# Reciprocal row sums of a two-layer attention kernel: through a DRAM row instead of matmuls, middle loop written out

## The chip, the cores and the metric

The kernel runs on one core of one Trainium2 chip. The metric is the device time of one execution in microseconds (us); a time given for a kernel is the median of its runs.

## What is computed

The input is `x`, 8 images of 128 channels by 1024 pixels. Two attention layers follow each other. Cut to what matters:

```python
# layer 0, for every image; N = 1024, C = 128
theta, phi, g = (conv1x1(x, w, b) for w, b in ...)         # [C, N] each
attn = softmax(theta.T @ phi, axis=-1)                     # [N, N]
y = (attn @ g.T).reshape(C, 32, 32)                        # plain reshape of [N, C]
z = (1 - w) * x + w * conv1x1(y, wz_w, wz_b)
# layer 1
q, k, v = Wq @ z + bq, Wk @ z + bk, Wv @ z + bv            # 16, 16 and 128 channels
att = softmax(q.T @ k / 4, axis=-1)                        # [N, N]
out = gamma * (v @ att.T)                                  # [C, N]
result = Wf @ concat(out, z) + bf
```

All is fp32. In the kernel, wide products are made of two rounded parts (`_hi`, `_lo`) and three matmuls.

## The kernel before

Pixels are cut into halves of 512 queries. A block is (layer, image b, half h): four units of 128 queries by 1024 keys, 32 blocks and 128 units in all. The list `BLOCKS` alternates a block of layer 0 for image i with a block of layer 1 for image i-2 or i-1; at the end five blocks of layer 1 follow each other. Every engine runs through the same list of steps, one unit a step. In step k:

- TensorE makes the scores of unit k into PSUM (`unit_scores`, six matmuls in layer 0, two in layer 1), small groups, one chunk of values of an earlier block (`value_chunk`, L525 to L527, six matmuls into `accum`), more small groups, and then the eight transposes of the probabilities of unit k-1 (`unit_transposes`, L501), which wait for the exponential of that unit.
- VectorE takes the maximum of unit k's scores (L757) and the low part of the transposed probabilities of unit k-2 (L767). ScalarE makes their high part (L646) and the exponential of unit k-1 with its row sums (L637; the last record of it is the read of the accumulator).
- GpSimd splits operands into high and low parts and adds `f_part` to the result in `o_sb` (L952). SyncE issues nearly all DMAs, in one queue and in the order of the steps.

Small groups (projections, the turn of y, z, q and k, values, and `r`) all go through one PSUM bank, `misc`, one after the other. `_schedule()` says by hand in which step each stands, ahead of the value chunk (0) or behind it (1). Steps 20 to 99 are a loop: five trips of 16 steps (`engine.Fori`), with k here the first step of a trip; the steps ahead of it and behind it are written out. Waits inside the loop compare semaphores with registers that hold the trip's number.

The part in question is the scale of layer 1. VectorE makes the reciprocals of a block's row sums as `r_inv`, 128 queries on the partitions and 4 columns (L848, in step 4 gb + 5 for block number gb). The output of layer 1 has channels on the partitions and queries along the row, so the 512 reciprocals are wanted as one row in all 128 partitions, `r_rows`. To get it, GpSimd splits `r_inv` into two parts (L870, L939) and multiplies each with an identity, 128x512 (L943), and TensorE multiplies a matrix of ones with both (the `r` group, L572 and L573), which puts the row into every partition of `misc`. ScalarE copies it into `r_rows` (L687), and VectorE multiplies `accum` with it into `o_sb` in step 4 gb + 10 (L832), on which GpSimd's sum and the store follow. There are 16 such blocks; the last is handled apart (L839), since its result lies in the PSUM of the scores.

Of the kernel before, what the change touches and what calls it, by code (L numbers as in the profile page):

```python
# [65 lines left out]
def _schedule():  # L66
    at = {k: ([], []) for k in range(LAST_STEP)}

    def put(k, when, *groups):
        at[k][when].extend(groups)  # L70

    for n in range(4):
        put(n, 1, ("g", 0, n))
    put(5, 0, ("theta", 1, 0))
    put(5, 1, ("theta", 1, 1))
    put(6, 1, ("phi", 1, 0))
    put(7, 0, ("phi", 1, 1))
# [12 lines left out]
    put(16, 0, ("theta", 2, 0))  # L90
    put(16, 1, ("v", 0, 0))
    put(17, 0, ("theta", 2, 1))
    put(17, 1, ("v", 0, 1))
    put(18, 0, ("phi", 2, 0))
    put(18, 1, ("v", 0, 2))
    put(19, 0, ("phi", 2, 1))
    put(19, 1, ("v", 0, 3))
    for i in range(2, B):
        k = LOOP_FROM + PERIOD * (i - 2)
        put(k, 0, ("y", i - 1, 0))  # L100
        put(k, 1, ("f", i - 2, 1))
        put(k + 1, 0, ("g", i, 0))
        put(k + 1, 1, ("z", i - 1, 0))
        put(k + 2, 0, ("g", i, 1))
        put(k + 2, 1, ("y", i - 1, 1))
        put(k + 3, 0, ("g", i, 2))
        put(k + 3, 1, ("g", i, 3))
        put(k + 4, 1, ("z", i - 1, 1))
        put(k + 5, 0, ("r", i - 2, 0))
        if i == B - 1:  # L110
            continue
        put(k + 6, 1, ("f", i - 1, 0))
        put(k + 7, 1, ("qk", i - 1, 0))
        put(k + 9, 1, ("qk", i - 1, 1))
        put(k + 11, 0, ("theta", i + 1, 0))
        put(k + 11, 1, ("r", i - 2, 1))
        put(k + 12, 0, ("theta", i + 1, 1))
        put(k + 13, 0, ("phi", i + 1, 0))
        put(k + 14, 0, ("phi", i + 1, 1))
        put(k + 8, 1, ("v", i - 1, 0))  # L120
        put(k + 10, 1, ("v", i - 1, 1))
        put(k + 14, 1, ("v", i - 1, 2))
        put(k + 15, 1, ("v", i - 1, 3))
    t = LOOP_FROM + PERIOD * (B - 3)
    put(t + 6, 1, ("f", B - 2, 0))
    put(t + 7, 1, ("qk", B - 2, 0))
    put(t + 8, 1, ("qk", B - 2, 1))
    put(t + 10, 1, ("y", B - 1, 0))
    put(t + 11, 0, ("v", B - 2, 0))
    put(t + 11, 1, ("v", B - 2, 1))  # L130
    put(t + 12, 0, ("z", B - 1, 0))
    put(t + 12, 1, ("v", B - 2, 2))
    put(t + 13, 0, ("f", B - 2, 1))
    put(t + 13, 1, ("v", B - 2, 3))
    put(t + 14, 1, ("y", B - 1, 1))
    put(t + 15, 1, ("qk", B - 1, 0))
    put(t + 16, 1, ("r", B - 3, 1))
    put(t + 17, 0, ("z", B - 1, 1))
    put(t + 17, 1, ("f", B - 1, 0))
    put(t + 18, 1, ("qk", B - 1, 1))  # L140
    put(t + 19, 1, ("r", B - 2, 0))
    for n in range(4):
        put(t + 20 + n, 1, ("v", B - 1, n))
    put(t + 24, 1, ("r", B - 2, 1))
    put(t + 25, 1, ("f", B - 1, 1))
    put(t + 27, 1, ("r", B - 1, 0))
    put(t + 30, 1, ("r", B - 1, 1))
    return at

# [30 lines left out]
SPLIT_COLS = 5 * P  # L180


def build(nc, x, x_tiles, weights_t, columns, qk_bias, g_bias, gates, out):
    f32, f32r = mybir.dt.float32, mybir.dt.float32r
    ALU, ACT, AX = mybir.AluOpType, mybir.ActivationFunctionType, mybir.AxisListType

    with ExitStack() as ctx:
        def sb(name, shape, dt=f32):
            return ctx.enter_context(nc.sbuf_tensor(name, shape, dt))
# [50 lines left out]
        r_lo = sb("r_lo", [P, TPB])  # L240
        diag_hi = sb("diag_hi", [P, HALF], f32r)
        diag_lo = sb("diag_lo", [P, HALF], f32r)
        r_rows = sb("r_rows", [P, HALF])
        ut = sb("ut", [P, 2, HALF])
        y_full = sb("y_full", [P, HALF])
        y_hi = sb("y_hi", [P, HALF], f32r)
# [81 lines left out]
        z_split = sem("z_split")  # L328
        last_scaled = sem("last_scaled")
        out_ready = sem("out_ready")  # L330
        stored = [sem("stored_0"), sem("stored_1")]


# [11 lines left out]

        def groups(group, it):
            n = ORDER[group]
            if not isinstance(it, int) and n < LOOP_GROUPS:
                kind, b, h = group
                n = max(n, ORDER[kind, b + 1, h] - GROUPS_PER_PERIOD)  # L350
            return n + 1 + GROUPS_PER_PERIOD * it
# [13 lines left out]
        def f(ap):  # L365
            return ap.bitcast(f32)

        def steps(engine, emit):

            for k in range(LOOP_FROM):  # L370
                emit(k, 0)
            with engine.Fori(0, LOOP_TRIPS) as it:
                for k in range(LOOP_FROM, LOOP_FROM + PERIOD):
                    emit(k, it)
            for k in range(LOOP_TO, LAST_STEP):
                emit(k, 0)

# [41 lines left out]
        def _(sp):  # L419
# [8 lines left out]
            def emit(k, it):  # L428
# [12 lines left out]
                for kind, b, h in SCHEDULE[k][0] + SCHEDULE[k][1]:  # L441
                    if kind == "qk":
                        keys = k_of(b)
                        sp.wait_ge(qk_hi_ready, halves(b, h, it, 2))
                        sp.dma_start(f(keys[ROW:2 * ROW, cols(h)]), f(keys[0:ROW, cols(h)])).then_inc(k_copied[h], 16)
                gb = drained_block(k)
                if gb is not None and BLOCKS[gb][0] == 1:
                    _, b, h = BLOCKS[gb]
# [13 lines left out]
        def _(pe):  # L462
# [67 lines left out]
            def small(group, it):  # L530
# [35 lines left out]
                elif kind == "f":  # L566
                    last = three(misc[:, :], w_hi[:, W_F2:W_F2 + P], w_lo[:, W_F2:W_F2 + P],
                                 z_hi[:, cols(h)], z_lo[:, cols(h)])
                elif kind == "r":

                    pe.wait_ge(diag_ready, 2 * out_count(block_index(1, b, h), it))
                    nc.tensor.matmul(misc[:, :], ones_r[:, :], diag_hi[:, :], start=True, stop=False)  # L572
                    last = nc.tensor.matmul(misc[:, :], ones_r[:, :], diag_lo[:, :], start=False, stop=True)  # L573
                else:

                    pe.wait_ge(consts_ready, 3)
                    nc.tensor.matmul(misc[:, 0:P], w_all[:, W_V:W_V + P], w_all[:, W_F1:W_F1 + P], start=True, stop=True)
                    last = nc.tensor.matmul(misc[:, P:P + 1], w_all[:, W_F1:W_F1 + P], col[:, 3:4],
                                            start=True, stop=True)
# [36 lines left out]
        def _(act):  # L616
# [33 lines left out]
            def small(group, it):  # L650
# [21 lines left out]
                    nc.scalar.activation(k[0:ROW, cols(h)], misc[KROWS:P, :], ACT.Identity,  # L672
                                         bias=qk_b[KROWS:P, 0:1]).then_inc(qk_hi_ready, 1)
                elif kind == "f":
                    if h == 1 and not isinstance(it, int):

                        act.wait_ge(v_split, halves(b, 0, it, 2))
                    elif b > 0 and b != B - 2:
# [5 lines left out]
                                         bias=f_bias[:, :]).then_inc(misc_drained, 1)  # L684
                else:

                    nc.scalar.activation(r_rows[:, :], misc[:, :], ACT.Copy).then_inc(misc_drained, 1)  # L687

            def keep_x(b, it):
                act.wait_ge(x_fetched, 16 * (b + 1) + 16 * it)  # L690
# [26 lines left out]
        def _(dve):  # L717
# [105 lines left out]
            def emit(k, it):  # L823
                gb = drained_block(k)
                if gb is not None and BLOCKS[gb][0] == 1:
                    _, b, h = BLOCKS[gb]
                    dve.wait_ge(misc_drained, groups(("r", b, h), it))
                    if b > 0:
                        dve.wait_ge(stored[h], 16 * b + 16 * it)
                    if gb < len(BLOCKS) - 1:  # L830
                        dve.wait_ge(pv_done, chunks(gb, CPB - 1, it))
                        nc.vector.tensor_tensor(o_sb[:, cols(h)], accum[:, :], r_rows[:, :],  # L832
                                                ALU.mult).then_inc(accum_drained, 1)
                    else:
                        dve.wait_ge(misc_drained, groups(("f", b, h), it))
                        for pair in range(2):
                            dve.wait_ge(pv_done, chunks(gb, 2 * pair + 1, it))
                            at = last_cols(pair)
                            nc.vector.tensor_tensor(o_sb[:, at], last_result(pair), r_rows[:, at.start - HALF:at.stop - HALF],  # L839
                                                    ALU.mult).then_inc(last_scaled, 1)  # L840
                            dve.wait_ge(last_scaled, pair + 1)
                            nc.vector.tensor_tensor(o_sb[:, at], o_sb[:, at], f_of(b)[:, at],
# [21 lines left out]
        def _(pool):  # L864
# [59 lines left out]
            def emit(k, it):  # L924
                if k in SPLIT_X:
                    split_x(SPLIT_X[k], it)
                gb = summed_block(k - 1)
                if gb is not None and BLOCKS[gb][0] == 1:
                    _, b, h = BLOCKS[gb]
                    n = out_count(gb, 0)  # L930

                    pool.wait_ge(r_inv_ready, blocks(gb, it))
                    if n > 1 or not isinstance(it, int):

                        last = ORDER["r", b, 0] if h else ORDER["r", b - 1, 1] if b else ORDER["r", b, 1] - GROUPS_PER_PERIOD
                        pool.wait_ge(misc_ready, last + 1 + GROUPS_PER_PERIOD * it)
                    round_to(r_hi[:, :], r_inv[:, slot(gb), :]).then_inc(r_split, 1)
                    pool.wait_ge(r_split, 2 * n - 1 + 4 * it)
                    nc.gpsimd.tensor_tensor(r_lo[:, :], r_inv[:, slot(gb), :], f(r_hi[:, :]), ALU.subtract).then_inc(r_split, 1)  # L939
                    pool.wait_ge(r_split, 2 * n + 4 * it)  # L940
                    eye = ident[:, :].unsqueeze(1).broadcast_to([P, TPB, P])
                    for diag, r in ((diag_hi, f(r_hi[:, :])), (diag_lo, r_lo[:, :])):
                        nc.gpsimd.tensor_tensor(diag[:, :].rearrange("p (n q) -> p n q", n=TPB), eye,  # L943
# [62 lines left out]
```

## Time and profile before

| | |
|---|---|
| Time, median of 3 runs (lowest to highest) | 540.46 us (540.21 to 540.64) |
| The profiled execution: its time | 540.45 us |
| The profiled execution: its span | 538.6 us |
| TensorE busy, matmuls | 519.5 us |
| VectorE busy | 415.9 us |
| ScalarE busy | 371.5 us |
| GpSimd busy | 303.0 us |

The span runs from the first to the last instruction of the profiled execution; its time has 1.85 us more around it. Busy times of the engines overlap, so they don't add up to the span. PE is TensorE, PEld its weight loads, DVE VectorE, ACT ScalarE, POOL GpSimd and SP SyncE; L501 is line 501 of the kernel. Matmuls are pipelined: their records overlap, and the distance of two starts says more than a duration.

### The profile page before, as it was taken

How to read it: one execution, taken by the hardware profiler on the slowest of the kernel's cores; microseconds unless marked ns; L12 is line 12 of the kernel's file. 1: busy time of each engine (PE TensorE's matmuls, PEld its weight loads, DVE VectorE, ACT ScalarE, POOL GpSimd, SP SyncE). 2: the span in 40 equal slices, each digit the busy share in tenths (PEclk: the TensorE clock that was granted, in tenths of full speed). 3: DMA queues.
4: the chain of work that ended last, by engine and by line, in shares of the span. 5: the costliest groups of instructions: out<-in, count | busy, mean ns of one | idle time of the engine just before them, and what ended most of it. 6: DMA issues, size and time to landing. Idle time of an engine off the chain costs nothing.

```text
span 538.6 us, 9732 instructions
## 1 busy us (share of the span) xinstructions
PE 519.5 (96%) x2933; PEld 436.6 (81%) x2933; DVE 415.9 (77%) x617; ACT 371.5 (69%) x668; POOL 303.0 (56%) x288
## 2 busy tenths in 40 slices
PE   7898899999999999999999999999999999899996
PEld 5677778888888888888888888888888887687886
DVE  5947677697787977788877888679778787888873
ACT  4765478658775688657876588765877557787763
POOL 1576266695277753865457852679527770364442
PEclk9999999999999999999999999999999999999999
DMA  5010000011000110002000030001200010000011
GB/s 180 17 40 2 5 6 0 2 40 65 6 22 0 43 59 5 19 0 97 10 0 19 0 102 5 0 19 32 70 5 19 1 39 30 1 3 29 1 40 39
DMA packets 6550, 14.46 MB, mean 27 GB/s; under 512 B 1280, under 2 KB 1792, under 8 KB 6528
## 3 DMA queue, kind: packets, MB, share of 16 engines
q1 hardware_dynamic: 6384, 14.05, 7.7%
q8 instruction: 12, 0.20, 0.1%
q10 hardware_dynamic: 144, 0.13, 0.1%
q14 instruction: 10, 0.08, 0.1%
HBM read 8.93 MB, written 4.19 MB: 24 GB/s over the span
## 4 chain that ended last, share of the span: by engine, by line
PE 83%; ACT 7%; DVE 4%; issue 3%; POOL 1%; DMA 1%; ACTq 0%; DVEq 0%
PE trans L501 18%; PE accum L525 10%; PE accum L527 10%; PE accum L526 10%; PE scores L491 5%; PE scores L465 5%; PE scores L467 5%; PE scores L466 5%; PE misc L552 3%; PE misc L465 3%; PE misc L467 3%; PE misc L466 3%; ACT probs L637 3%; ACT pt_hi L646 2%; PE misc L557 1%
## 5 line engine op out<-in xcount | busy, mean ns | idle before, releaser
L767 DVE TENSOR_TENSOR pt_lo<-trans,pt_hi 128x512 fp32r<-128x512 f32 x256 | 164.8, 685 | 66.3 <-ACT pt_hi L646 64.1
L646 ACT ACTIVATE pt_hi<-trans 128x512 fp32r<-128x512 f32 x256 | 138.9, 596 | 71.8 <-PE trans L501 70.6
L757 DVE TENSOR_REDUCE neg_max<-scores 128x1 f32<-128x1024 f32 x128 | 155.5, 1215 | 1.1 <-PE scores L467 1.1
L637 ACT ACTIVATE probs<-scores,neg_max 128x1024 f32<-128x1024 f32 x128 | 143.7, 1123 | 4.9 <-DVE neg_max L757 4.5
L501 PE MATMUL trans<-ident,probs 128*128 128x128 f32 x1024 | 134.3, 274 | 6.5 <-ACT probs L637 5.9
L501 PEld LDWEIGHTS trans<-ident,probs 128*128 128x128 f32 x1024 | 115.5, 141 | 19.5 <-ACT probs L637 8.2
L525 PE MATMUL accum<-pt_hi,g_hi 128*128 128x512 f32 x136 | 54.4, 400 | 0.0
L527 PE MATMUL accum<-pt_hi,g_lo 128*128 128x512 f32 x136 | 53.5, 393 | 0.0
L526 PE MATMUL accum<-pt_lo,g_hi 128*128 128x512 f32 x136 | 53.3, 392 | 0.0
L465 PE MATMUL scores<-phi_hi,theta_hi 128*128 128x512 f32 x112 | 49.0, 437 | 0.2 <-POOL phi_lo L883 0.2
L870 POOL TENSOR_TENSOR theta_hi<-proj_full,zero 128x512 fp32r<-128x512 f32 x14 | 14.5, 1039 | 60.9 <-ACT proj_full L665 60.9
L467 PE MATMUL scores<-phi_hi,theta_lo 128*128 128x512 f32 x112 | 44.2, 394 | 0.0
L466 PE MATMUL scores<-phi_lo,theta_hi 128*128 128x512 f32 x112 | 43.9, 392 | 0.0
L525 PE MATMUL accum<-pt_hi,v_hi 128*128 128x512 f32 x96 | 38.8, 404 | 0.0
L527 PE MATMUL accum<-pt_hi,v_lo 128*128 128x512 f32 x96 | 37.7, 392 | 0.0
L797 DVE TENSOR_TENSOR values_full<-misc,values_full 128x256 f32<-128x256 f32 x64 | 27.1, 424 | 13.6 <-ACT values_full L659 11.3
L526 PE MATMUL accum<-pt_lo,v_hi 128*128 128x512 f32 x96 | 37.6, 392 | 0.0
L870 POOL TENSOR_TENSOR y_hi<-y_full,zero 128x512 fp32r<-128x512 f32 x16 | 16.6, 1040 | 33.4 <-DVE y_full L803 33.4
L870 POOL TENSOR_TENSOR z_hi<-z_full,zero 128x512 fp32r<-128x512 f32 x16 | 16.6, 1040 | 33.1 <-DVE z_full L811 33.1
L491 PE MATMUL scores<-k_op,q_op 96*128 96x512 f32 x96 | 34.2, 437 | 0.0
L527 PEld LDWEIGHTS accum<-pt_hi,g_lo 128*128 128x128 f32 x136 | 25.5, 188 | 5.9
L525 PEld LDWEIGHTS accum<-pt_hi,g_hi 128*128 128x128 f32 x136 | 25.5, 188 | 5.4
(158 smaller groups left out, 1019.6 us busy)
## 6 DMA issues: line engine op xcount, KB each, us to landing
x_keep<-x_dram SPq DMA_DIRECT2D x8, 512.0 KB, 3.2
out_dram<-o_sb SPq DMA_DIRECT2D x15, 256.0 KB, 2.1
x_raw<-x_tiles_dram SPq DMA_DIRECT2D x7, 512.0 KB, 3.6
k_op<-k_op SPq DMA_DIRECT2D x12, 64.0 KB, 2.0
x_raw<-x_tiles_dram SPq DMA_DIRECT2D x2, 256.0 KB, 3.8
w_all<-weights_t_dram SPq DMA_DIRECT2D x1, 336.0 KB, 3.7
out_dram<-o_sb SPq DMA_DIRECT2D x2, 128.0 KB, 1.9
w_all<-weights_t_dram ACTq DMA_DIRECT2D x1, 128.0 KB, 3.8
```

The source lines that it names most:

```text
L465: nc.tensor.matmul(dst, hi_l, hi_r, start=True, stop=False)
L466: nc.tensor.matmul(dst, hi_l, lo_r, start=False, stop=False)
L467: return nc.tensor.matmul(dst, lo_l, hi_r, start=False, stop=True)
L491: last = nc.tensor.matmul(dst, q_of(b)[0:KROWS, q0:q0 + P], k_of(b)[0:KROWS, cols(half)], start=True, stop=True)
L501: last = nc.tensor.transpose(trans[:, n * P:(n + 1) * P], probs[:, k % 2, n * P:(n + 1) * P], ident[:, :])
L525: nc.tensor.matmul(dst, hi[:, tile], p_hi, start=(n == 0), stop=False)
L526: nc.tensor.matmul(dst, hi[:, tile], p_lo, start=False, stop=False)
L527: last = nc.tensor.matmul(dst, lo[:, tile], p_hi, start=False, stop=(n == KT - 1))
L637: nc.scalar.activation(probs[:, k % 2, :], scores[:, k % 2, :], ACT.Exp, bias=neg_max[:, k % 4:k % 4 + 1], accum_out=row_sum[:, slot(gb), ...
L646: nc.scalar.activation(pt_hi[:, gb % 2, 4 * bank:4 * bank + 4, t * P:(t + 1) * P], trans[:, cols(bank)].rearrange("p (n q) -> p n q", n=4) ...
L757: nc.vector.tensor_reduce(neg_max[:, k % 4:k % 4 + 1], scores[:, k % 2, :], AX.X, ALU.max, negate=True).then_inc(max_ready, 1)
L767: nc.vector.tensor_tensor(pt_lo[at], trans[:, cols(bank)].rearrange("p (n q) -> p n q", n=4), f(pt_hi[at]), ALU.subtract).then_inc(pt_lo_r ...
```

## The change

Two things are changed together. For the 15 blocks of layer 1 but the last, the `r` group, its two parts and the copy go. Instead SyncE writes `r_inv` to a row of 512 values in DRAM (`r_turned`, one for each half), 128 x 4 pieces of 4 bytes, waits for it to land, and reads the row back into all 128 partitions of `r_rows`, which now has a tile for each half. VectorE waits for that read in place of the copy. The last block keeps its matmuls. The loop over five trips is written out by Python with the same steps, so that the waits compare with constants; `Trip` only marks that a step belongs to a trip.

```diff
-        put(k + 5, 0, ("r", i - 2, 0))
-        put(k + 11, 1, ("r", i - 2, 1))
...
-    put(t + 16, 1, ("r", B - 3, 1))
-    put(t + 19, 1, ("r", B - 2, 0))
-    put(t + 24, 1, ("r", B - 2, 1))
-    put(t + 27, 1, ("r", B - 1, 0))
     put(t + 30, 1, ("r", B - 1, 1))
...
+class Trip(int):
+    pass
...
-            with engine.Fori(0, LOOP_TRIPS) as it:
+            for trip in range(LOOP_TRIPS):
                 for k in range(LOOP_FROM, LOOP_FROM + PERIOD):
-                    emit(k, it)
+                    emit(k, Trip(trip))
...
+                gb = summed_block(k)
+                if gb is not None and BLOCKS[gb][0] == 1 and gb < len(BLOCKS) - 1:
+                    _, b, h = BLOCKS[gb]
+                    sp.wait_ge(r_inv_ready, blocks(gb, it))
+                    sp.dma_start(r_turned[h].rearrange("(t p) -> p t", t=TPB), r_inv[:, slot(gb), :],
+                                 allow_slow_non_contiguous=True).then_inc(r_out[h], 16)
+                    sp.wait_ge(r_out[h], 16 * (b + 1) + 16 * it)
+                    if b > 0 or isinstance(it, Trip):
+                        sp.wait_ge(stored[h], 16 * b + 16 * it)
+                    sp.dma_start(r_rows[h][:, :], r_turned[h].partition_broadcast(P)).then_inc(r_in[h], 16)
...
-                    pe.wait_ge(diag_ready, 2 * out_count(block_index(1, b, h), it))
+                    pe.wait_ge(diag_ready, 2)
...
-                    dve.wait_ge(misc_drained, groups(("r", b, h), it))
+                    if gb < len(BLOCKS) - 1:
+                        dve.wait_ge(r_in[h], 16 * (b + 1) + 16 * it)
+                    else:
+                        dve.wait_ge(misc_drained, groups(("r", b, h), it))
...
-                gb = summed_block(k - 1)
-                if gb is not None and BLOCKS[gb][0] == 1:
...
+                if summed_block(k - 1) == len(BLOCKS) - 1:
+                    gb = len(BLOCKS) - 1
                     pool.wait_ge(r_inv_ready, blocks(gb, it))
```

In SyncE's queue the new pair stands behind the copies of keys of its step and ahead of the store of its step.

## Rows read from the trace of the kernel before

**Rows 1.** The page: busy time, and the last chain, by engine.

```profile
PE 519.5 (96%) x2933; PEld 436.6 (81%) x2933; DVE 415.9 (77%) x617; ACT 371.5 (69%) x668; POOL 303.0 (56%) x288
...
PE 83%; ACT 7%; DVE 4%; issue 3%; POOL 1%; DMA 1%; ACTq 0%; DVEq 0%
```

**Rows 2.** Busy time by stretch: PE, PEld, DVE, ACT, POOL, clock, DMA.

```profile
200.00:240.00 40.00, 39.84 (x229) 33.63 (x228) 30.71 (x45) 28.54 (x52) 22.89 (x22) 1.00 0.02 8
440.00:480.00 40.00, 37.46 (x214) 31.14 (x213) 31.59 (x45) 29.80 (x55) 13.41 (x14) 1.00 0.07 24
```

**Rows 3.** Removed instructions by tile: ns (min/median/max), first and last start.

```profile
L943 POOL TENSOR_TENSOR diag_hi<-ident,r_hi x16: 1039/1040/1042, 109.3 to 529.7; 128x512 fp32r<-128x512 f32 x16
...
L572 PE MATMUL misc<-diag_hi,ones_r x16: 389/396/398, 119.0 to 533.2; 128*128 128x512 f32 x16
...
L687 ACT ACTIVATE r_rows<-misc x16: 587/598/612, 120.3 to 533.9; 128x512 f32<-128x512 f32 x16
```

**Rows 4.** TensorE's timeline: start us, us, what, [idle before <-releaser].

```profile
248.79 1.03 PE L501 MATMUL trans<-ident,probs 128*128 128x128 f32 x8
...
268.66 1.09 PE L501 MATMUL trans<-ident,probs 128*128 128x128 f32 x8 [0.16 <-ACT probs L637]
...
273.05 0.40 PE L572 MATMUL misc<-diag_hi,ones_r 128*128 128x512 f32 x1
...
273.52 1.03 PE L501 MATMUL trans<-ident,probs 128*128 128x128 f32 x8
...
485.87 1.09 PE L501 MATMUL trans<-ident,probs 128*128 128x128 f32 x8 [0.66 <-ACT probs L637]
...
513.90 1.03 PE L501 MATMUL trans<-ident,probs 128*128 128x128 f32 x8
```

**Rows 5.** ScalarE's timeline: the accumulator reads that precede those transposes.

```profile
248.19 0.21 ACT L637 ACTIVATION_READ_ACCUMULATOR probs<-scores,neg_max 128x1 f32 x1
...
268.34 0.19 ACT L637 ACTIVATION_READ_ACCUMULATOR probs<-scores,neg_max 128x1 f32 x1
...
271.32 0.21 ACT L637 ACTIVATION_READ_ACCUMULATOR probs<-scores,neg_max 128x1 f32 x1
...
513.31 0.20 ACT L637 ACTIVATION_READ_ACCUMULATOR probs<-scores,neg_max 128x1 f32 x1
```

**Rows 6.** The chain that ended last, near its end: start us, us.

```profile
525.65 0.24 PE misc L572
```

**Rows 7.** VectorE's timeline: reciprocals and products of two blocks.

```profile
260.83 0.17 DVE L848 RECIPROCAL r_inv<-row_sum 128x4 f32<-128x4 f32 x1
...
280.65 0.69 DVE L832 TENSOR_TENSOR o_sb<-accum,r_rows 128x512 f32<-128x512 f32 x1
...
514.30 0.17 DVE L848 RECIPROCAL r_inv<-row_sum 128x4 f32<-128x4 f32 x1
...
526.78 0.69 DVE L832 TENSOR_TENSOR o_sb<-accum,r_rows 128x512 f32<-128x512 f32 x1 [1.69 <-ACT r_rows L687]
```

**Rows 8.** SyncE's timeline: the copy of keys in step k+9.

```profile
265.73 0.51 SPq L445 DMA_DIRECT2D k_op<-k_op  x1
```

**Rows 9.** DMA queues and issues: KB each, us to landing.

```profile
q8 instruction: 12, 0.20, 0.1%
...
x_keep<-x_dram SPq DMA_DIRECT2D x8, 512.0 KB, 3.2
out_dram<-o_sb SPq DMA_DIRECT2D x15, 256.0 KB, 2.1
...
col<-columns_dram SPq DMA_DIRECT2D x1, 2.5 KB, 3.1
```

**Rows 10.** Weight loads idle, 120 to 430 us, then all: total, times, longest.

```profile
PEld accum L525 <- issue: 1.7, 5, 0.3
...
PEld accum L525 <- issue: 2.4, 6, 0.7
...
PEld misc L465 <- issue: 0.9, 2, 0.7
```

More of the change, by code:

```diff
@@ L180, with build @@
 SPLIT_COLS = 5 * P
-def build(nc, x, x_tiles, weights_t, columns, qk_bias, g_bias, gates, out):
+class Trip(int):
+    pass
+def build(nc, x, x_tiles, weights_t, columns, qk_bias, g_bias, gates, out, r_turned):
     f32, f32r = mybir.dt.float32, mybir.dt.float32r
@@ L242, in build @@
         diag_lo = sb("diag_lo", [P, HALF], f32r)
-        r_rows = sb("r_rows", [P, HALF])
+        r_rows = [sb("r_rows_0", [P, HALF]), sb("r_rows_1", [P, HALF])]
         ut = sb("ut", [P, 2, HALF])
@@ L330, in build @@
         out_ready = sem("out_ready")
+        r_out = [sem("r_out_0"), sem("r_out_1")]
+        r_in = [sem("r_in_0"), sem("r_in_1")]
         stored = [sem("stored_0"), sem("stored_1")]
@@ L347, in groups @@
             n = ORDER[group]
-            if not isinstance(it, int) and n < LOOP_GROUPS:
+            if isinstance(it, Trip) and n < LOOP_GROUPS:
                 kind, b, h = group
@@ L674, in small @@
                 elif kind == "f":
-                    if h == 1 and not isinstance(it, int):
+                    if h == 1 and isinstance(it, Trip):
                         act.wait_ge(v_split, halves(b, 0, it, 2))
@@ L685, in small @@
                 else:
-                    nc.scalar.activation(r_rows[:, :], misc[:, :], ACT.Copy).then_inc(misc_drained, 1)
+                    nc.scalar.activation(r_rows[h][:, :], misc[:, :], ACT.Copy).then_inc(misc_drained, 1)
             def keep_x(b, it):
@@ L831, in emit @@
                         dve.wait_ge(pv_done, chunks(gb, CPB - 1, it))
-                        nc.vector.tensor_tensor(o_sb[:, cols(h)], accum[:, :], r_rows[:, :],
+                        nc.vector.tensor_tensor(o_sb[:, cols(h)], accum[:, :], r_rows[h][:, :],
                                                 ALU.mult).then_inc(accum_drained, 1)
@@ L838, in emit @@
                             at = last_cols(pair)
-                            nc.vector.tensor_tensor(o_sb[:, at], last_result(pair), r_rows[:, at.start - HALF:at.stop - HALF],
+                            nc.vector.tensor_tensor(o_sb[:, at], last_result(pair), r_rows[h][:, at.start - HALF:at.stop - HALF],
                                                     ALU.mult).then_inc(last_scaled, 1)
@@ L926, in emit @@
                     split_x(SPLIT_X[k], it)
-                gb = summed_block(k - 1)
-                if gb is not None and BLOCKS[gb][0] == 1:
-                    _, b, h = BLOCKS[gb]
-                    n = out_count(gb, 0)
+                if summed_block(k - 1) == len(BLOCKS) - 1:
+                    gb = len(BLOCKS) - 1
                     pool.wait_ge(r_inv_ready, blocks(gb, it))
-                    if n > 1 or not isinstance(it, int):
-                        last = ORDER["r", b, 0] if h else ORDER["r", b - 1, 1] if b else ORDER["r", b, 1] - GROUPS_PER_PERIOD
-                        pool.wait_ge(misc_ready, last + 1 + GROUPS_PER_PERIOD * it)
                     round_to(r_hi[:, :], r_inv[:, slot(gb), :]).then_inc(r_split, 1)
-                    pool.wait_ge(r_split, 2 * n - 1 + 4 * it)
+                    pool.wait_ge(r_split, 1)
                     nc.gpsimd.tensor_tensor(r_lo[:, :], r_inv[:, slot(gb), :], f(r_hi[:, :]), ALU.subtract).then_inc(r_split, 1)
-                    pool.wait_ge(r_split, 2 * n + 4 * it)
+                    pool.wait_ge(r_split, 2)
                     eye = ident[:, :].unsqueeze(1).broadcast_to([P, TPB, P])
@@ L1002 @@
     out = nc.dram_tensor("out_dram", (B, C, N), mybir.dt.float32, kind="ExternalOutput").ap()
-    build(nc, *args, out)
+    r_turned = [nc.dram_tensor(f"r_turned_{h}", (HALF,), mybir.dt.float32, kind="Internal").ap() for h in range(2)]
+    build(nc, *args, out, r_turned)
     r = run_bass_kernel_spmd(nc, [{f"{name}_dram": v for name, v in arrays.items()}], core_ids=[0])
```

## The prediction, made before the change was run

> **What bounds the kernel now.** I read the page of the profile first: TensorE is busy 519.5 of 538.6 us and its lines hold 83% of the chain that ended last, so the question is whether work taken from TensorE comes off the time [rows 1]. The table of stretches then shows where it is full: in the middle loop it is busy 39.84 of 40 us, in the straight part behind the loop 37.46 of 40, while VectorE has 30.7 to 31.6 and ScalarE 28.5 to 29.8 [rows 2]. VectorE and ScalarE are thus not short of time on the whole, but they can be late in a single step. So I went step by step: every step of TensorE ends with eight transposes of `probs` (L501), and they wait for the exponential of the unit before. The distance between these two is the slack of a step. The reader can take it from two timelines. ScalarE's last record of an exponential is the read of the accumulator; where TensorE did wait, that record ended at 268.34 + 0.19 = 268.53 [rows 5] and the transposes began at 268.66 [rows 4]. Hence the earliest start is the end of that record plus 0.13 us. The clock granted to TensorE is 1.00 in both stretches [rows 2], the 2.4 GHz level, so no clock change enters the sum.
>
> **What leaves TensorE.** One `r` group is two matmuls (L572, L573), each recorded with 396 ns, sixteen of each [rows 3]. The records overlap, so their duration is not their price. In the row of starts, the transposes that stand right behind a group follow its first matmul by 273.52 - 273.05 = 0.47 us [rows 4], and that is its price. Fifteen of the sixteen go (that of the last block stays): 15 x 0.47 = 7.05 us, the most that this part can give. What is given depends on the slack of the step in which each group lies:
> - Step k+5 of each of the five trips (the `r` of half 0). The group runs right ahead of the step's value matmuls. The accumulator record ends at 248.19 + 0.21 = 248.40 [rows 5], so the transposes can't start before 248.53; they start at 248.79 [rows 4]. Of 0.47 only 0.26 is gained, and 0.21 becomes a wait for ScalarE. The exponential itself doesn't move forward, since it hangs on the transposes before, which lie ahead of the removed group. The other trips show this slack within 0.01 us. 5 x 0.26 = 1.30.
> - Step k+11 (the `r` of half 1). 271.32 + 0.21 + 0.13 = 271.66 [rows 5] against 273.52 [rows 4]: slack 1.86, the whole group is gained. 5 x 0.47 = 2.35.
> - Behind the loop, five groups. The first, at step 105, stands like that of k+11 in a step of the first layer with three matmuls for a score half, and I take it whole: 0.47. The groups of steps 116 and 119 lie ahead of transposes that already waited for the exponential, 0.66 us at the first [rows 4] and nearly as long at the second: taking 0.47 away only makes these waits longer, gain 0. The group of step 124: 513.31 + 0.20 + 0.13 = 513.64 [rows 5] against 513.90 [rows 4], gain 0.26. The group of step 127 is itself in the chain that ended last, and work of TensorE follows it there [rows 6]: 0.47.
>
> The sum is 1.30 + 2.35 + 0.47 + 0.26 + 0.47 = 4.85 us. A shift once won is kept, because ScalarE and VectorE wait for TensorE again in the next steps and so move with it.
>
> **What leaves the others.** GpSimd loses two 1.04 us products a block and two small ones, ScalarE a copy of 598 ns, fifteen times each [rows 3]: more than 31 us and 9 us. I book nothing for either. ScalarE's copy lies behind the exponential of its step, in time that it otherwise spends waiting for the transposes; the cover of GpSimd is that its busy share in the loop is 23 of 40 us [rows 2]. It may make TensorE's waits for split operands rarer, but there are next to none in the loop.
>
> **What comes in.** For each of 15 blocks SyncE now waits for the reciprocal, issues a write of 128 x 4 values to DRAM, waits for its landing, waits for the last store of the same half (one trip old in the loop), and issues a read of 2 KB into each of 128 partitions. VectorE then waits for that read before its product (L832). Neither transfer is in this trace. For the read the nearest rows are the store of the same size, 2.1 us to landing, and the loads of `x_keep`, twice the size, 3.2 us. For the write the nearest is `col`, 128 pieces of 20 bytes, 3.1 us [rows 9]. The write has 512 pieces of 4 bytes. From below it costs the 2.1 us of a wide store; from above I let all of the 3.1 us grow with the pieces, 4 x 3.1 = 12.4 us. I take about 3.5 us, nearer to the row of small pieces, since that row's time can't be mostly pieces: the 256 KB store of 128 pieces lands sooner.
>
> Time at hand: an issue occupies SyncE for 0.51 us in the row, which I take for each. In step k+9 the reciprocal is ready at 261.0, but the copy of the keys stands ahead of it in the queue and is issued up to 265.73 + 0.51 = 266.24 [rows 8]. From there 0.51 + 3.5 + 0.51 + 3.2 = 7.7 us give 273.9, against the product at 280.65 [rows 7]: 6.7 us to spare. The half-0 blocks have no such copy ahead. The shortest is the last but one block: reciprocal at 514.30 + 0.17, product at 526.78, which with `r_rows` early could go at about 525.6, when the value matmuls end: 11.1 us for 7.7 [rows 6, 7]. So VectorE gains no wait, and loses one of 1.7 us there.
>
> Behind SyncE's new waits are, in order: the store of an earlier block, the load of `x_raw`, the fetch of `x_keep`, the copies of keys. In a trip the next of these after step k+1 is at k+4 and after k+9 the store at k+14, five steps of about 4 us later, so they find the queue free. Cost 0; without that cover a store would go out late, and nobody waits for it but the next product of the same half.
>
> The Trainium skill (DMA: Bandwidth & Descriptors, Rules for kernel authors) states that a strided last dimension lowers to one descriptor per element, and that a plain DMA with a rearranged pattern is 19 times off the hardware transpose. If that factor held for this write, an estimate from that page and the 2.1 us row is 40 us for a write. The count of pieces is the same as mine, and no row here has such a transfer.
>
> **The loop written out.** In the loop TensorE's weight loads ahead of a value matmul sit idle five times, once a trip, 0.3 us each, with no releaser [rows 10]. They lie under running matmuls, so their going gives 0. The page of the profile shows 12 packets of instructions, 0.20 MB, on one queue [rows 9], for a program that stores the loop body once: 69 of 133 steps. Written out, the other 64 steps need 12 x 64 / 69 = 11 more. The straight parts ahead of and behind the loop already run from such blocks, and three more idle spells of this kind, 1.6 us together, are all that these parts show [rows 10]. I book 0.
>
> **Sum.** The profiled execution took 540.45 us, span 538.6 and 1.85 around it; the median is 540.46. 540.46 - 4.85 = 535.6 us.
>
> **Rivals.**
> - *All 7.05 us are given*: 533.4 us. For it: ScalarE is 10 us idle in 40, so another order of its work might catch up. Against: the slack of 0.26, read directly. Chance 0.13.
> - *Most of the gain turns into waits*: at steps 116 and 119 TensorE waits already, and if the steps after a removed group do so too, only the k+11 groups pay, less a wait: 2 us, 538.5. Chance 0.08.
> - *TensorE is only seemingly the bound*, all is given back: 540.4 us. Against: 39.84 of 40 busy, with one wait of 0.16 a trip [rows 2, 4]. Chance 0.06.
> - *The write is slow* (ends slower). VectorE stands at the product in its order, and behind it the low parts that the next transposes need. In the k+9 blocks 280.65 - 266.24 - 0.51 - 0.51 - 3.2 = 10.2 us are left for the write, in the last but one block 525.6 - 514.47 - 4.2 = 6.9 us. I allow 1 us more for VectorE's idle time in a step (9.3 us in 40). At 12.4 us of write: 5 x 1.2 + 4.5 = 10.5 us lost against 4.85 won, 546.1 us. It decides from about 11.5 us on. Against it: only full growth with the pieces gets there. Chance 0.05.
> - *The write is handled piece by piece, tens of us.* Past about 12 us every further us is paid by each of 15 blocks: at 20 us, some 15 x 8 = 120 us more, about 655 us. Against it: 128 small pieces landed in 3.1 us, with a fixed part in it [rows 9]. Chance 0.02. The factor of 19 on that page of the Trainium skill would put it here.
> - *The instructions come too late.* The 12 packets take 0.1% of 16 engines' span, 8.6 / 12 = 0.7 us each [rows 9]. If the engine stood still for every one of the 11 new ones, 11 x 0.7 = 7.7 us are lost against 4.85 won, 543.3 us; with a landing of 2.1 us on top of each it would be 23 us more. Against: the straight parts [rows 10]. Chance 0.04.
>
> The forecast has what is left, 0.62. A difference of 0.2% (1.1 us) is what a measurement can tell from none. Faster: 0.62 + 0.13 + 0.08 = 0.83; same 0.06; slower 0.11. The range reaches down to the full gain, 533.3, and up to the case of waits, 538.6; above it lie 0.06 + 0.11 = 0.17, and a little of the forecast's own spread.
>
> **What the new profile would show.** One L572 instead of sixteen. In step k+5 the transposes wait about 0.2 us for ScalarE's `probs`, five times, and at steps 116 and 119 the waits grow from about 0.66 to 1.1. The period of the loop falls by about 0.73 us. The write lands in 2 to 5 us, the read in 2 to 4; VectorE's product has no wait for a DMA. About 23 packets on that instruction queue instead of 12, with no idle spell of TensorE beside them. I am wrong if the product waits for the read, if TensorE stops with no releaser, or if the new waits at the transposes add up to much more than 2.2 us.

## The result: faster by 0.3%, a third of what was predicted

| | before | after |
|---|---|---|
| Median (lowest to highest), 20 runs each | 540.46 us (539.97 to 543.09) | 538.9 us (537.33 to 541.52) |
| Ratio, 95% interval | | 0.9967 (0.9952 to 0.9982) |
| Profiled execution: time, span | 540.45, 538.6 us | 538.18, 536.4 us |

The forecast was 535.6 us, its range 533.3 to 538.6: the time lies above the range, by 0.3 us. The page of the kernel after, against [rows 1] and [rows 9] (busy time, the last chain by engine, instruction queue, the landing of the transfers):

```profile
PE 515.9 (96%) x2903; PEld 430.8 (80%) x2903; DVE 415.0 (77%) x617; ACT 364.2 (68%) x653; POOL 267.4 (50%) x228
...
q8 instruction: 24, 0.39, 0.4%
...
PE 81%; ACT 7%; DMA 4%; DVE 4%; issue 3%; POOL 1%; SPq 0%; ACTq 0%; DVEq 0%
...
r_rows<-r_turned SPq DMA_DIRECT2D x15, 256.0 KB, 4.7
out_dram<-o_sb SPq DMA_DIRECT2D x15, 256.0 KB, 3.5
...
r_turned<-r_inv SPq DMA_DIRECT2D x15, 2.0 KB, 8.2
```

Work left every engine that should lose some, ScalarE 7 us and GpSimd 36, and neither shows in the time. What is new is that DMA has 4% of the last chain, where it had 1%. The chain in order of time shows where (start us, us, what):

```profile
483.10 0.10 DVE r_inv L861
483.19 0.02 issue
483.21 8.15 DMA r_turned<-r_inv
491.36 0.02 issue
491.38 0.33 SPq L455
491.70 0.04 issue
491.75 4.70 DMA phi_hi<-phi_hi
496.45 0.14 issue
496.58 0.70 PE scores L501 x2
```

These are the steps 117 to 120, in the straight part behind the loop. The row of reciprocals takes 8.15 us to land in DRAM (I had taken 3.5). SyncE then issues the 256 KB read, and right behind it the last copy of keys, 64 KB, which in this stretch of the kernel before landed in 1.9 us and here takes 4.7. TensorE's list of waits has it as a new line, and at the start of step 120 it stops there, behind the transposes of step 119 (us in total, times, longest):

```profile
PE scores L501 <- DMA phi_hi<-phi_hi: 1.7, 1, 1.7
```

The rest of the prediction can be read from the distance of two steps' transposes, in us. Step k+5 here means from the transposes of the step before to its own; k counts from the start of a trip. The third column is the kernel before with its loop written out, the fourth the changed kernel without the transfers, both described below.

| | before | loop written out | no transfers | after |
|---|---|---|---|---|
| k+5 (`r` of half 0 removed) | 3.20 | 3.20 | 2.88 | 2.87 |
| k+6 (nothing removed) | 3.44 | 3.42 | 3.71 | 3.73 |
| k+11 (`r` of half 1 removed) | 4.86 | 4.87 | 4.40 | 4.40 |
| Period of the loop | 63.98 | 63.83 | 63.28 | 63.27 |
| Step 120 (first scores of the last image) | 3.18 | 3.19 | 3.19 | 5.10 |
| Step 128 (behind the product of the block before the last) | 3.74 | 3.75 | 3.74 | 3.94 |

The period fell by 0.71 us; 0.73 had been predicted. But it is not made of the parts of the prediction, as step k+6 shows.

One plain fact belongs ahead of the experiments. Executions of one kernel fall into groups by their mean granted clock of TensorE, and, but for one run of 542.10 us at full clock, the lower the clock the longer the time (number of runs in brackets):

| runs at a mean clock of | 0.999 to 1.000 | 0.996 to 0.997 | 0.993 to 0.994 |
|---|---|---|---|
| before, beside experiments 1, 2, 3 and 5 | 540.1 to 541.0 and 542.10 (17) | none | none |
| before, beside the other experiments | 540.1 to 540.8 (16) | 542.16 (1) | none |
| after, the 20 of the result | 537.3 to 538.2 (7) | 538.5 to 539.8 (7) | 540.6 to 541.5 (6) |
| after, repeated (experiment 8) | 537.1 to 537.7 (4) | 538.5 to 539.5 (6) | 540.6 to 541.1 (2) |

The 20 runs of the kernel before in the result are not in this table, since their clocks are not on record. Their times fall in two groups too: 13 took 540.0 to 540.6 us, and 7 took 542.1 to 543.1. So the kernel before has the slower group as well, in 7 of 20 runs here and in 2 of the 34 above, but its median lies in the faster one.

At full clock the change is worth 3 us (540.4 against 537.4). In the median 1.4 us of that are missing, because two runs in three of the changed kernel lose clock, and its median lies among them.

### The profile page after: what moved, and what is told of

Same layout as the page of the kernel before. It is cut to its first block, busy times and chain, and to the rows that moved or that the text cites. A ratio compares the mean times of both kernels' runs of the same rounds, so it can differ in the third digit from the quotient of the medians.

```text
span 536.4 us, 8342 instructions
## 1 busy us (share of the span) xinstructions
PE 515.9 (96%) x2903; PEld 430.8 (80%) x2903; DVE 415.0 (77%) x617; ACT 364.2 (68%) x653; POOL 267.4 (50%) x228
## 4 chain that ended last, share of the span: by engine, by line
PE 81%; ACT 7%; DMA 4%; DVE 4%; issue 3%; POOL 1%; SPq 0%; ACTq 0%; DVEq 0%
PE trans L511 18%; PE accum L535 10%; PE accum L537 9%; PE accum L536 9%; PE scores L501 5%; PE scores L475 5%; PE scores L477 4%; PE scores L476 4%; PE misc L562 3%; PE misc L475 3%; PE misc L477 3%; PE misc L476 3%; ACT probs L647 2%; ACT pt_hi L656 2%; DMA r_turned<-r_inv 2%
## 5 line engine op out<-in xcount | busy, mean ns | idle before, releaser
L883 POOL TENSOR_TENSOR g_hi<-values_full,zero 128x512 fp32r<-128x512 f32 x18 | 18.7, 1040 | 38.0 <-DVE values_full L807 38.0
```

Of the source, the lines that this page charges most:

```text
L883: return nc.gpsimd.tensor_tensor(hi, full, zero[:, :].broadcast_to([P, full.shape[1]]), ALU.add)
```

## The experiments

All were run beside the kernel before, whose medians were 540.40 us (experiments 1, 2, 3 and 5) and 540.44 us (the others). "Full clock" is the group of 0.999 and more.

**1. No transfers** (`e1_no_r`). What do both edits give when nothing comes in their place? The layer-1 scale of 15 blocks is left out: `r_rows` holds ones.

```diff
-                    sp.wait_ge(r_inv_ready, blocks(gb, it))
-                    sp.dma_start(r_turned[h].rearrange("(t p) -> p t", t=TPB), r_inv[:, slot(gb), :],
-                                 allow_slow_non_contiguous=True).then_inc(r_out[h], 16)
...
-                    sp.dma_start(r_rows[h][:, :], r_turned[h].partition_broadcast(P)).then_inc(r_in[h], 16)
...
+            nc.vector.memset(r_rows[0][:, :], 1.0).then_inc(r_in[0], 1)
+            nc.vector.memset(r_rows[1][:, :], 1.0).then_inc(r_in[1], 1)
```

> The changed kernel without the write and the read of the reciprocals: r_rows is filled with ones once at the start, so the result of layer 1 is not scaled by its row sums in 15 of 16 blocks. It shows what the removed matmuls and the written-out loop are worth with no transfer. My theory (the sum of slacks, 4.85 us, was right, and the rest was lost in a late copy of keys near the end): 535.6 us, ratio 0.991, no wait of TensorE for a DMA. Rival (the loop written out costs time, or the removed matmuls are worth less than the slacks say): it is no faster than the changed kernel, 538 to 539 us, ratio 0.997.

Measured: 535.33 us, ratio 0.9916 (0.9898 to 0.9934); at full clock 535.2. So everything that the changed kernel lacks against the forecast of 535.6 comes in with the transfers: at full clock 537.4 - 535.2 = 2.2 us. The rest is that more runs are in the slower groups. The table above also shows what I had not seen: against the loop written out, 0.32 is won in step k+5, and 0.29 given back in k+6. TensorE's timeline of this kernel, from the transposes of k+5:

```profile
246.70 1.09 PE L501 MATMUL trans<-ident,probs 128*128 128x128 f32 x8
247.54 0.71 PE L491 MATMUL scores<-k_op,q_op 96*128 96x512 f32 x2
248.25 0.47 PE L525 MATMUL accum<-pt_hi,g_hi 128*128 128x512 f32 x1
248.56 0.40 PE L526 MATMUL accum<-pt_lo,g_hi 128*128 128x512 f32 x1
```

And VectorE's, in the same stretch:

```profile
246.30 1.22 DVE L759 TENSOR_REDUCE neg_max<-scores 128x1 f32<-128x1024 f32 x1
247.43 0.68 DVE L836 TENSOR_TENSOR o_sb<-accum,r_rows 128x512 f32<-128x512 f32 x1
```

The value matmul starts 248.25 - 247.54 = 0.71 us behind the scores, when these end, and 0.14 us after VectorE's product has ended (248.11). Now the kernel before:

```profile
249.58 0.71 PE L491 MATMUL scores<-k_op,q_op 96*128 96x512 f32 x2
250.13 0.40 PE L525 MATMUL accum<-pt_hi,g_hi 128*128 128x512 f32 x1
```

These are rows of the same place in the kernel before: the value matmul follows 0.55 us behind the start of the scores, overlapping them. The value matmul overwrites `accum`, which the product reads; k+6 is the first value chunk of the next block. With TensorE earlier, the product of the block before is late by 0.16. The other 0.13 us of the 0.29 is paid for the two stops: transposes that had to wait run 0.85 instead of 0.79 us to the next start, and a value matmul that had to wait 0.31 instead of 0.23. The list of waits does not name VectorE for this stop. It shows only in the weight loads ahead of a value matmul, as "issue": 11 idle spells where the kernel before has 6 [rows 10]. The kernel after has the same:

```profile
PEld accum L535 <- issue: 4.5, 11, 0.7
```

**2. The loop written out and nothing else** (`e2_unrolled`).

```diff
-            with engine.Fori(0, LOOP_TRIPS) as it:
+            for trip in range(LOOP_TRIPS):
                 for k in range(LOOP_FROM, LOOP_FROM + PERIOD):
-                    emit(k, it)
+                    emit(k, Trip(trip))
```

> The kernel before with only its loop written out; all 16 r groups stay. My theory: same as before, 540.5 us, ratio 0.999 to 1.001. Rival (instruction supply or anything else in the written-out loop takes the missing 2 to 3 us): 542 to 543 us, ratio 1.004.

Measured: 539.45 us, ratio 0.9994 (0.9981 to 1.0007), which is no difference. At full clock there is one: eight runs of 539.2 to 539.9 against 540.1 to 541.0, some 1.0 us. The period of the loop is 0.13 us shorter on the mean of four trips, some 0.7 us in five. In the timelines of this kernel, TensorE's and then ScalarE's, the place of [rows 4] and [rows 5] where TensorE waits once a trip:

```profile
267.74 1.09 PE L505 MATMUL trans<-ident,probs 128*128 128x128 f32 x8
```

```profile
267.49 0.19 ACT L641 ACTIVATION_READ_ACCUMULATOR probs<-scores,neg_max 128x1 f32 x1
```

Here 0.06 us pass between the end of the accumulator read and the transposes, with waits on constants. In the loop, with the awaited value worked out in a register, it was 0.13. The weight loads' spells with no releaser at these transposes are gone too; the kernel before had them:

```profile
PEld trans L501 <- issue: 1.5, 5, 0.3
```

So the loop costs a little where a wait is tight, and I had booked 0. Of the 5.2 us that experiment 1 gained at full clock, 1.0 is the loop's and 4.1 the matmuls'. The profiles, read from the transposes of step 20 to those of step 128, give 0.7 and 4.0. The rest lies outside that stretch; ahead of step 20 the profiles of these kernels differ by up to 0.8 us (99.8 to 100.7 us), which no run here explains. The rival of late instructions is settled here: 24 packets, where 23 were counted ahead, and no new stop of TensorE.

**3. One read issued later** (`e6_one_read_later`). If the read ahead of the last copy of keys is the fault, moving this one of 15 behind it must bring the loss back.

```diff
+                late = block_index(1, B - 2, 0)
...
+                if gb == late:
+                    gb = None
+                if summed_block(k - 2) == late:
+                    gb = late
+                if gb is not None and BLOCKS[gb][0] == 1 and gb < len(BLOCKS) - 1:
+                    _, b, h = BLOCKS[gb]
                     sp.wait_ge(r_out[h], 16 * (b + 1) + 16 * it)
...
                     sp.dma_start(r_rows[h][:, :], r_turned[h].partition_broadcast(P)).then_inc(r_in[h], 16)
```

> The changed kernel with one of its 15 reads, that of block 28, issued two steps later in SyncE's queue, behind the last copy of keys instead of ahead of it. My theory (this copy is issued late, or lands late because the 256 KB read stands ahead of it in the same DMA rings, and TensorE waits 1.7 us for it): the wait goes, and with it the spread from run to run; 535.6 to 536.5 us, ratio 0.991 to 0.993. Rival (the loss is spread over all 15 blocks or lies in the loop): at most 0.5 us better than the changed kernel, ratio 0.996.

Measured: 535.63 us, ratio 0.9922 (0.9903 to 0.994). SyncE's timeline now has the copy first:

```profile
482.54 0.37 SPq L451 DMA_DIRECT2D r_turned<-r_inv  x1
490.76 0.52 SPq L445 DMA_DIRECT2D phi_hi<-phi_hi  x1
491.32 0.58 SPq L468 DMA_DIRECT2D out_dram<-o_sb  x1
492.00 0.41 SPq L462 DMA_DIRECT2D r_rows<-r_turned  x1
```

The write is as slow as before, the copy is issued when its keys are ready and lands in 2.0 us, and TensorE has no wait for it. One read issued later was worth 3.3 us of the median: 1.9 at full clock (535.6 against 537.5 in the 20 runs of the result), the rest in fewer runs that lose clock (2 of 6).

**4. A small read in the same place** (`e7_small_read`). Is the copy late because it is issued behind the pair, or because it shares the DMA engines with 256 KB? The read stays where it was, but for this one block goes into one partition. The other partitions scale that block by what an earlier block left.

```diff
-                    sp.dma_start(r_rows[h][:, :], r_turned[h].partition_broadcast(P)).then_inc(r_in[h], 16)
+                    wide = P if gb != block_index(1, B - 2, 0) else 1
+                    sp.dma_start(r_rows[h][0:wide, :], r_turned[h].partition_broadcast(wide)).then_inc(r_in[h], 16)
```

> The changed kernel, with the read of block 28 cut from 128 partitions to one (2 KB in place of 256 KB; the other 127 keep old values, so this block is scaled wrongly). SyncE still stands at the landing of this block's write ahead of the last copy of keys, so this copy is issued as late as before, 0.4 us behind its data, but no large read stands ahead of it. Theory A (the copy lands late because the read is ahead of it in the same DMA rings): the 1.7 us wait of TensorE goes, 536 us, ratio 0.992. Theory B (it is late because it is issued late): the wait stays above 1 us, 537.5 to 539 us.

Measured: 535.82 us, ratio 0.9913 (0.99 to 0.9926). The order of issue is that of the changed kernel, the write again as slow; SyncE's timeline:

```profile
482.30 0.37 SPq L450 DMA_DIRECT2D r_turned<-r_inv  x1
490.20 0.30 SPq L456 DMA_DIRECT2D r_rows<-r_turned  x1
490.55 0.52 SPq L445 DMA_DIRECT2D phi_hi<-phi_hi  x1
```

Step 120 takes 3.18 us, without a wait. The copy lands in 3.0 us instead of 4.7. So SyncE's standing at the wait for the write did not do the harm by itself; the 256 KB just ahead of the copy did. The Trainium skill (DMA: Bandwidth & Descriptors, Queues, rings and completion order) states that a queue's transfers share its rings on the same engines and that each engine takes their descriptors in ring order; the three landings, 2.0 with nothing ahead, 3.0 behind 2 KB, 4.7 behind 256 KB, agree.

**5. The write in larger pieces** (`e4_rows_of_four`). Query 4p + t instead of 128 t + p makes the write 128 pieces of 16 bytes; the product reads `r_rows` with a stride instead.

```diff
-                    sp.dma_start(r_turned[h].rearrange("(t p) -> p t", t=TPB), r_inv[:, slot(gb), :],
-                                 allow_slow_non_contiguous=True).then_inc(r_out[h], 16)
+                    sp.dma_start(r_turned[h].rearrange("(p t) -> p t", t=TPB), r_inv[:, slot(gb), :]).then_inc(r_out[h], 16)
...
-                        nc.vector.tensor_tensor(o_sb[:, cols(h)], accum[:, :], r_rows[h][:, :],
+                        nc.vector.tensor_tensor(o_sb[:, cols(h)].rearrange("q (t p) -> q t p", t=TPB),
+                                                accum[:, :].rearrange("q (t p) -> q t p", t=TPB),
+                                                r_rows[h][:, :].rearrange("q (p t) -> q t p", t=TPB),
```

> The changed kernel with the write as 128 pieces of 16 bytes in place of 512 of 4 bytes; the row in DRAM is then in another order, and VectorE reads it with a stride of four elements in its product. My theory (the write's 8 us come from the number of small pieces): the write lands in 3 to 4 us, the read is issued some 5 us earlier and is out of the way of the key copy; 535.6 to 536.5 us, ratio 0.991 to 0.993, if the strided product stays at 0.68 us. Rival (the write is slow because it goes to DRAM at all): it still lands after 6 to 8 us and the time stays at 538 to 539. If the stride doubles the product's time, 15 x 0.7 us on VectorE, of which most is hidden in the loop.

Measured: 538.51 us, ratio 0.9958 (0.9945 to 0.997). The landing of the 15 writes, taken by the line that issues them (L450 in both kernels), in this kernel and then in the changed one:

```profile
DMA to landing us min/median/max: 1.4/1.7/2.8
```

```profile
DMA to landing us min/median/max: 8.0/8.2/10.1
```

With a quarter of the pieces, each four times as long, the same 2 KB land in 1.7 us instead of 8.2, nearly five times sooner, and the wait for the copy of keys is gone: with a quick write the read is long done when the copy comes. That confirms that the write's length brought the two together. But the product with its strided operand takes 1.08 us instead of 0.68, and TensorE pays for it (list of waits):

```profile
PE accum L534 <- DVE o_sb L844: 1.9, 5, 0.4
```

Five waits of 0.4 us, one a trip, the step k+6 now 4.11 us against 3.73. This is the same cause as in experiment 1 in a larger dose: a product longer by 0.40 us makes the step longer by 0.38. The cure costs what it heals.

**6. The product taken off the path** (`e8_f_first`). On top of 3, the group `f` of step k+6 goes ahead of the value chunk, three matmuls that need nothing of `accum`.

```diff
-        put(k + 6, 1, ("f", i - 1, 0))
+        put(k + 6, 0, ("f", i - 1, 0))
```

> The version with one read moved, and the f group of step k+6 put ahead of the value chunk instead of behind it. In this step TensorE's first value matmul of a block waits until VectorE's product has read accum; the group gives it 0.7 us more. My theory (of the 0.3 us that each removed group of step k+5 wins, all but 0.04 goes into this wait): 5 trips x 0.28 = 1.4 us more, 534.2 us, ratio 0.989, and the distance of the transposes of steps k+5 and k+6 falls from 3.71 to about 3.43 us. Rival (the wait is something else, or f ahead delays another thing): 535.6 us or more.

Measured: 534.94 us, ratio 0.9895 (0.988 to 0.991). Step k+6 takes 3.49 us instead of 3.71, so 0.22 x 5 = 1.1 us are back, 1.4 expected. From step 20 to step 128 the profile is shorter than that of experiment 3 by 1.0 us; the median gives 0.7, and step 20 came 0.5 us later in this profile, the unexplained spread of the start. What is still lost lies in the last value step of the block before the last, 4.04 us (3.96 in experiment 3) against 3.74: its read is late. VectorE's timeline:

```profile
522.85 0.69 DVE L852 TENSOR_TENSOR o_sb<-accum,r_rows 128x512 f32<-128x512 f32 x1 [3.00 <-DMA r_rows<-r_turned]
```

**7. The block before the last in larger pieces** (`e9_last_by_fours`). Kernel 6, with the layout of 5 for this one block, whose write then has 16-byte pieces.

```diff
+                    if gb == len(BLOCKS) - 2:
+                        sp.dma_start(r_turned[h].rearrange("(p t) -> p t", t=TPB), r_inv[:, slot(gb), :]).then_inc(r_out[h], 16)
...
```

> As the run before it, and the last but one block writes its reciprocals as 128 pieces of 16 bytes, with a strided product (1.08 us in place of 0.68) for this one block. In the changed kernel this product started at 525.97 us instead of about 524, when its values were done. My theory (this read is late too, which costs TensorE 0.2 us in the profile and more when the write lands later): 0.0 to 0.3 us better than the run before, 534.0 us. Rival (there is enough idle time behind it, or the longer product costs it): the same or 0.2 us worse.

Measured: 534.31 us, ratio 0.9882 (0.9867 to 0.9897), four runs. Against kernel 6 that is 0.6 us, with overlapping runs; the profile decides:

```profile
520.78 1.10 DVE L856 TENSOR_TENSOR o_sb<-accum,r_rows 128x512 f32<-128x512 f32 x1 [0.71 <-PE accum L547]
```

The product now waits for TensorE, as it should, and the step is back at 3.75 us. It is the fastest version that was run: 6.1 us below the kernel before, 4.6 below the change as it was made.

**8. The changed kernel again** (`a_again`), for the spread of its runs.

> The changed kernel once more, unchanged, on the same chip as the three above: 537.4 to 541 us, ratio 0.997, with a spread of several us in which the landing of the write varies.

Measured: 538.88 us, ratio 0.9967 (0.9952 to 0.9982), the same as the first time. The profiled execution is one of those with a mean clock of 0.997. Busy time by stretch (PE, PEld, DVE, ACT, POOL, granted clock, DMA share, GB/s):

```profile
490.00:495.60 5.60, 3.13 (x18) 2.24 (x17) 5.09 (x7) 4.80 (x8) 0.00 (x0) 1.00 0.28 107
495.60:499.00 3.40, 3.40 (x9) 2.63 (x9) 1.23 (x1) 0.22 (x2) 0.00 (x0) 0.50 0.00 0
499.00:503.00 4.00, 4.00 (x30) 3.65 (x29) 2.92 (x5) 2.89 (x6) 0.00 (x0) 1.00 0.06 1
```

And what TensorE did just ahead of the middle one:

```profile
492.95 1.09 PE L511 MATMUL trans<-ident,probs 128*128 128x128 f32 x8 [1.10 <-ACT probs L647]
495.42 1.06 PE L501 MATMUL scores<-phi_hi,theta_hi 96*128 96x512 f32 x2 [1.37 <-DMA phi_hi<-phi_hi]
496.27 0.63 PE L535 MATMUL accum<-pt_hi,x_hi 128*128 128x512 f32 x1
```

At the end of step 119 and the start of step 120 TensorE stood still for 1.10 and then 1.37 us, and was granted 1.00 (2.4 GHz) there; from 495.6 to 499.0 it was granted 0.50 (1.2 GHz), with value matmuls 0.43 us apart instead of 0.23, and then 1.00 again. Step 120 takes 6.36 us, against 5.10 in the first profile, where stops of 1.12 and 1.70 us went by without loss of clock. The profile of experiment 5 has another such stretch, at another place: the transposes of step 109 stop for 1.82 us, and the next step takes 4.80 us instead of 3.21.

```profile
457.50 1.09 PE L510 MATMUL trans<-ident,probs 128*128 128x128 f32 x8 [1.82 <-ACT probs L646]
```

```profile
458.80:462.20 3.40, 3.40 (x12) 2.63 (x11) 2.42 (x3) 1.58 (x3) 0.00 (x0) 0.50 0.02 5
```

This stop, of 1.80 to 1.82 us, is in the profile of every kernel here. The kernel before has it as well, and in its profile the clock stayed at 1.00:

```profile
459.96 1.09 PE L501 MATMUL trans<-ident,probs 128*128 128x128 f32 x8 [1.82 <-ACT probs L637]
```

So there are two places, one old and one new, behind which a stretch at half clock was seen. The counts agree. Of the 32 runs of the changed kernel, which has the wait for the keys, 21 lost clock, 8 of them down to 0.993 or 0.994. Of the 43 runs of the seven other kernels with the loop written out, none of which has it, 10 lost clock, and none fell below 0.996. Of the 34 runs of the kernel before with a clock on record, 1 did; 7 of its 20 others were longer by the same 2 us, and I count them as such by their time alone. That runs at 0.994 have two such stretches fits the arithmetic (half of 3.4 us is 0.3% of 536), but no profile of one was taken. Counted so, the changed kernel had 0.9 stretches a run (13 runs with one and 8 with two, of 32) and the others 0.2: the wait for the keys costs 1.9 us at once and, as these counts suggest, often a stretch at half clock behind it. That written-out loops lose clock more often than the kernel before (10 of 43 against 8 of 54) is not shown.

## Why the prediction was wrong, step by step

- *Price of a group, 0.47 us, and the steps k+11, 105, 127*: right. They gave 0.46, 0.47 and 0.46. Step 124 gave 0.33, of which the next took 0.07 back: 0.26 in all, 0.26 predicted.
- *Steps 116 and 119, gain 0*: right, the waits grew from 0.66 to 1.12 us.
- *Step k+5, 5 x 0.26 = 1.30*: the step itself gave 0.33 (0.26 and the 0.07 of the loop's register wait, which I had taken as fixed). The sentence "a shift once won is kept" failed in the next step, where TensorE waits for VectorE's product. Measured 6.64 to 6.60 us over both steps: 0.04 a trip. The term was 1.1 us too high. I had asked which wait ends last at the transposes only, and never at the reuse of `accum`.
- *The loop written out, 0*: 1.0 us at full clock. This error is of the other sign, so the sum of both parts, 4.85 forecast, came out at 5.2 (4.7 between steps 20 and 128), and the period of the loop fit by the cancelling of two errors. Had only the sum been checked, both would have passed.
- *Landing of the write, taken at 3.5 us*: mis-sized by more than half. It took 8.2 us in the median, 8.0 to 10.1, where "2 to 5" was to be seen, though inside the bounds of 2.1 and 12.4. I chose the value near the row of 20-byte pieces and argued that its time can't be mostly pieces. The time of this write is mostly pieces: 1.7 us with 128 of them and 8.2 with 512. The read took 4.7 us, not 3.2. In the trips the product never waits for it, but what is left is small. In one trip the write was issued at 265.08, the read at 273.10, it landed 5.0 us later, and the product began at 278.86: some 0.8 us to spare where 6.7 had been worked out.
- *"The copies of keys ... find the queue free. Cost 0"*: the step that made the prediction wrong. It was shown for a trip and carried to the tail without looking. In steps 117 and 118 the reciprocal and the last copy of keys stand 8 us apart, and 8.15 us was what the write took. Had write and read landed in the 3.5 and 3.2 us assumed, both would have been over by then. Loss: 1.9 us in step 120, and, by the counts of experiment 8, the larger part of the loss of clock. No term of the sum was for clock: it took the granted clock of 1.00 in one profile as given for every run.
- *The block before the last "loses a wait of 1.7"*: it has one of 2.9 us, which the profile of the kernel after puts down to TensorE and that of experiment 8 to the read (2.8 us). 11.1 us were at hand, 8.2 + 5.1 = 13.3 were needed. It costs only 0.2 us.
- *The rivals*: the slow write was a rival, but I had placed its harm at VectorE's product and priced it there from 11.5 us on. It did its harm in SyncE's queue, at 8. An estimate from 8.5 us between the issues of write and copy, 0.3 for the read's issue and its 4.7 us: from a write of 3.5 us on, part of the read is still under way when the copy is issued. The 19-fold rule of the Trainium skill (DMA: Bandwidth & Descriptors, Rules for kernel authors) did not come into play: 512 pieces land in 8.0 to 10.1 us, not in 40. The case of "waits" at 538.5 is near the time by luck: the groups paid, and the loss came by another way.

What stays open: why the same write takes 8.0 us in one block and 10.1 in another; what makes TensorE lose clock in one execution and not in the next with the same waits; and why the share of such runs of the kernel before went from 7 of 20 to 1 of 17.

## What to carry to other kernels

A new transfer is to be looked at in every place where it is issued, the straight parts above all: what is next in its queue, how soon, and who waits for that. Where work is taken from the bounding engine, follow the next two steps too, and every wait in them (operands that come, and buffers that must come free), not just the one at the end of the step. A stop of TensorE can cost more than its length: a slower restart (0.06 to 0.08 us here), and in some executions half clock behind it. When landings are compared, take them by the line that issues them: all transfers that touch `r_turned` together, writes and reads, have a median of 6.5 us, which is neither the write's 8.2 nor the read's 4.7.

## What the runs showed of the hardware that I had not expected

- A row of 512 values in pieces of 4 bytes lands in DRAM in 8.0 to 10.1 us (median 8.2), in pieces of 16 bytes in 1.4 to 2.8 (1.7).
- A copy of 64 KB lands in 2.0 us alone, 4.7 and 4.5 (two profiles) right behind a read of 256 KB in the same queue.
- A multiply of 128x512 in fp32 takes 0.68 us, and 1.08 with one operand at a stride of four.
- A wait on a register in a loop adds some 0.07 us to the handoff between two engines against a wait on a constant (0.13 against 0.06).
- After two stops of TensorE, of 1.10 and 1.37 us, the granted clock was 0.50 for 3.4 us; stops of 1.12 and 1.70 us in another execution of the same kernel had no such effect. Behind one stop of 1.82 us the same happened in the profile of one kernel, and not in those of the others.
